# A transformer megakernel: TensorE's guard branch per round of scores instead of per block, first loads on another queue, a new order

**Trace summary.** How to read it: one execution, slowest core, us unless ns; L and a number is a source line. 1 busy time by engine, 2 the same in 40 slices (tenths; PEclk the granted TensorE clock), 3 DMA queues, 4 the chain that set the end, 5 groups by cost and what they waited for, 6 DMA issues and landing times.

```text
span 1127.9 us, 16434 instructions
## 1 busy us (share of the span) xinstructions
PE 1002.4 (89%) x5842; PEld 466.4 (41%) x5842; DVE 699.6 (62%) x1267; ACT 851.6 (76%) x1086; POOL 350.5 (31%) x318
## 2 busy tenths in 40 slices
PE   2898987997999789888988699889898998999998
PEld 1222234422632343234422253335224766656666
DVE  4213742576688358855877388737757989799200
ACT  0897995998789689887988499888997576663542
POOL 1000111123344134322433233333433646645300
PEclk8898998999899899978989899989998999999999
DMA  5863325147125232273225423441233122243020
GB/s 133 204 161 78 91 58 134 45 121 175 52 70 141 79 100 56 69 172 88 59 77 131 105 62 101 122 117 57 82 93 108 57 76 85 82 127 100 10 67 19
DMA packets 140091, 106.07 MB, mean 94 GB/s; under 512 B 91952, under 2 KB 107088, under 8 KB 139984
## 3 DMA queue, kind: packets, MB, share of 16 engines
q1 hardware_dynamic: 139840, 104.64, 34.6%
q10 hardware_dynamic: 144, 0.00, 0.0%
HBM read 75.25 MB, written 29.36 MB: 93 GB/s over the span
## 4 chain that ended last, share of the span: by engine, by line
PE 52%; issue 15%; ACT 13%; DVE 12%; POOL 4%; DMA 3%; SPq 2%; DVEq 0%; ACTq 0%; POOLq 0%
PE PS L1466 15%; PE PS L1498 9%; PE PS L1443 9%; ACT R L919 8%; PE PS L1625 4%; PE PS L1613 4%; DVE R L1266 2%; PE PS L1538 2%; DMA R<-VD 2%; DVE R L1257 2%; PE PS L1569 2%; ACT L891 2%; PE PS L1560 2%; POOL R L872 2%; DVE R L1091 1%
## 5 line engine op out<-in xcount | busy, mean ns | idle before, releaser
L919 ACT ACTIVATE R<-PS 128x1024 f32<-128x1024 f32 x512 | 487.1, 1039 | 112.4 <-PE PS L1443 110.1
L1466 PE MATMUL PS<-R 128*32 128x512 f32 x2048 | 305.6, 635 | 4.2 <-DVE R L1210 2.3
L872 POOL TENSOR_TENSOR R<-R 128x512 f32<-128x512 f32 x128 | 182.5, 1433 | 236.8 <-ACT R L994 144.2
L1443 PE MATMUL PS<-RA 32*128 32x512 f32 x1024 | 193.9, 517 | 68.9 <-issue 25.5
L1443 PEld LDWEIGHTS PS<-RA 32*128 32x128 f32 x1024 | 75.9, 189 | 304.4 <-ACT R L919 175.3
L1498 PE MATMUL PS<-RB,WR 128*128 128x512 f32 x640 | 184.3, 432 | 12.6 <-DVE R L1233 11.6
L1266 DVE TENSOR_TENSOR_SCAN R<-R 128x512 f32<-128x512 f32 x128 | 182.7, 1427 | 2.9
L891 ACT ACT_TABLE_LOAD x112 | 143.7, 1283 | 35.8 <-PE PS L1498 23.0
L1498 PEld LDWEIGHTS PS<-RB,WR 128*128 128x128 f32 x640 | 122.8, 198 | 78.7 <-issue 32.4
L1257 DVE TENSOR_TENSOR R<-R 128x512 f32<-128x512 f32 x128 | 110.8, 865 | 27.7 <-DMA R<-VD 20.6
L858 POOL TENSOR_TENSOR RB<-R,RB 128x512 fp32r<-128x512 f32 x48 | 70.5, 1471 | 164.5 <-DVE RB L1222 150.0
(11 more groups left out here) (123 smaller groups left out, 850.8 us busy)
## 6 DMA issues: line engine op xcount, KB each, us to landing
R<-VD SPq DMA_DIRECT2D x128, 256.0 KB
RA<-QD SPq DMA_DIRECT2D x64, 256.0 KB, 4.4
QD<-RA SPq DMA_DIRECT2D x56, 256.0 KB, 4.0
RA<-QD SPq DMA_DIRECT2D x64, 128.0 KB, 4.3
OD<-R SPq DMA_DIRECT2D x32, 256.0 KB, 2.1
R<-OD SPq DMA_DIRECT2D x128, 32.0 KB, 2.5
R<-in_Wa SPq DMA_DIRECT2D x12, 256.0 KB, 3.5
R<-in_Wb SPq DMA_DIRECT2D x12, 256.0 KB, 4.2
```

Source lines behind the costliest of these rows:

```text
L872: pool.tensor_tensor(st, st, Qc, ALU.mult).then_inc(S["qh"], 1)
L919: act.activation(PR[u % 4], bank(2 * s, 1024), ACT.Exp, scale=SC).then_inc(S["exp"], 1)
L1443: op = pe.matmul(bank(2 * s + h), exact(KS[k][p:p + 32, 128 * j:128 * j + 128]), exact(QS[k][p:p + 32, :]), start=True, stop=not guarded[0])
L1466: op = pe.matmul(bank(ob)[c:c + 32, :], VAF[b % 2][:, at:at + 32], PR[u % 4][:, 512 * h:512 * h + 512], start=(j == 0), stop=(j == 7), til ...
```

**Starting point.**

- time, median of 3: 1120.33 us
- profiled execution, its own time: 1129.73 us
- its span: 1127.9 us
- TensorE (PE) busy: 1002.4 us (89%)
- ScalarE (ACT) busy: 851.6 us (76%)
- VectorE (DVE) busy: 699.6 us (62%)
- GpSimd (POOL) busy: 350.5 us (31%)
- DMA: 106.07 MB, 94 GB/s
- L919, exponentials on ScalarE: 512 of 1039 ns, 487.1 us
- L1443, scores on TensorE: 1024 matmuls, 4 in a round
- mean granted TensorE clock: 0.949 of full speed

**Computes.**

```python
x = x + attn(layernorm(x))
...
Q = x @ wq + bq
K = x @ wk + bk
V = x @ wv + bv
Q = Q.reshape(B * H, S, D)
K = K.reshape(B * H, S, D)
V = V.reshape(B * H, S, D)
scores = jnp.einsum('bqd,bkd->bqk', Q, K) / jnp.sqrt(jnp.float32(D))
attn = jax.nn.softmax(scores, axis=-1)
ctx = jnp.einsum('bqk,bkd->bqd', attn, V)
```

**Patch.** TensorE's program is no longer played twice for each block. A step "guard" reads the flag into a register and has four conditional pieces for the maxima. Each of the 256 rounds of scores then chooses by that register between its plain and its guarded form, and all else on TensorE stands once. The loads of bv and of blocks 1 to 7 of x are issued by ScalarE instead of SyncE, and bv has a semaphore of its own, so that Q and K wait only for wA and bA. Block 0's stores of Q and K are cut into 1 + 3 quarters, as before 1 + 1 + 2, and the first pair is loaded right after the first quarter. The counts that others wait for are adjusted. ORDER is another string of the same steps.

```diff
@@ Plan.start
         self.add("keep", 0, 0, 0, 1)
-        for w in (1, 0):
-            self.add("keep", 0, w, 1, 2)
         self.add("load_pair", 0)
         for w in (1, 0):
-            self.add("keep", 0, w, 2, 4)
+            self.add("keep", 0, w, 1, 4)
@@ SyncE
-            load_x(0)
+            sp.dma_start(xblock(0), x_v[:, 0:4, :]).then_inc(S["x_in0"], 16)
             sp.dma_start(wA[:, :, :], io["wA"]).then_inc(S["small_in"], 16)
             sp.dma_start(bA[:, :], io["bA"]).then_inc(S["small_in"], 16)
-            for c in range(2):
-                sp.dma_start(bv2[64 * c:64 * c + 64, :, :],
-                             bass.AP(io["bv"].tensor, 8 * c, [[0, 64], [16, 8], [1, 8]])).then_inc(S["small_in"], 16)
-            for b in range(1, NBLK):
-                load_x(b)
@@ ScalarE
+            for c in range(2):
+                act.dma_start(bv2[64 * c:64 * c + 64, :, :],
+                              bass.AP(io["bv"].tensor, 8 * c, [[0, 64], [16, 8], [1, 8]])).then_inc(S["bv_in"], 16)
+            act.dma_start(gsel[:, :], io["gsel"]).then_inc(S["ones"], 16)
+            for b in range(1, NBLK):
+                act.dma_start(xblock(b), x_v[:, 4 * b:4 * b + 4, :]).then_inc(S["x_in%d" % b], 16)
...
-            act.dma_start(gsel[:, :], io["gsel"]).then_inc(S["ones"], 16)
@@ TensorE
             def split(b, w, bk):
-                need.wait_ge("small_in", 64)
+                need.wait_ge("small_in", 32)
...
+            def guard(b):
+                need.wait_ge("flag", b + 1)
+                pe.reg_load(flag_reg, flags[0:1, b:b + 1])
+                for piece in range(4):
+                    with pe.If_eq(flag_reg, 1):
+                        inner = need.inner()
+                        for n in range(16 * piece, 16 * piece + 16):
+                            maxima(inner, b, n)
...
+                def product(s, gg, stop):
                     for h in range(2):
                         p = 32 * (2 * h + gg)
                         op = pe.matmul(bank(2 * s + h), exact(KS[k][p:p + 32, 128 * j:128 * j + 128]),
-                                  exact(QS[k][p:p + 32, :]), start=True, stop=not guarded[0])
+                                       exact(QS[k][p:p + 32, :]), start=True, stop=stop)
+                    return op
+
+                with pe.If_eq(flag_reg, 1):
+                    inner = need.inner()
+                    inner.wait_ge("pair_in%d" % k, 64 * (pr // 3 + 1))
+                    inner.wait_ge("ones", 18)
+                    for s, gg in slots:
+                        room_in(inner, s)
+                        product(s, gg, False)
...
+                with pe.Else():
+                    need.wait_ge("pair_in%d" % k, 64 * (pr // 3 + 1))
+                    for s, gg in slots:
+                        room_in(need, s)
+                        product(s, gg, True).then_inc(S["scores"], 1)
...
-            play(0, begins[0])
-            for b in range(NBLK):
-                need.wait_ge("flag", b + 1)
-                pe.reg_load(flag_reg, flags[0:1, b:b + 1])
-                met, held = dict(need.met), dict(emptied)
-                with pe.If_eq(flag_reg, 1):
-                    guarded[0] = True
-                    maxima(b)
-                    play(begins[b], ends[b])
-                need.met, guarded[0] = met, False
-                emptied.clear()
-                emptied.update(held)
-                with pe.Else():
-                    play(begins[b], ends[b])
-            play(ends[-1], len(order))
+            for name, *at in order:
+                if name in does:
+                    does[name](*at)
```

More of the change, by code:

```diff
@@ L25 @@
 ORDER = (
[L26 to L40, removed]
@@ L41 @@
-    "sstbssdtsbssdsbdrtddrrbdsssssrbdsssddssststddbsrsrdpdsptdsspsrsppptdsrssdsddptdssdsdtrdrrsdszstdsddt"
-    "rssddsddssszdsdstsddrdssddsrdrrsdszsssdstddtsssdsdrsrstdsrdssrsdsddsdddtsdtdssdssrdsdsdsrddtddsdsdss"
-    "tdddstdddttddtdddtdddttddddtddddttddtdtdttztzzdddddddddddddddddddddddddddddddddddddddddddddddddddddd"
+    "xxxxxwxxxxxxqxqxqxxlxxxxxxxxwxxwqxxxxxxxxwxwxxxxxqxxwxxqwxxxfxxxxfxxlxxlxxxxxwxxwxxwxlxwxfxxqfwaxwxx"
+    "xxxwxxxxxxxxxwxaawwxxxwaxwwxxqxxwxlafxxxxxxxxxaqxxwxxaxxxwfxbxxwxqbxbbxqbxxfxxbxbbxxxxxlbbxxbqlbbbbb"
@@ new lines @@
+    "xbqlxbbbbxbxxxxbfxpxbxbxxppxxxarparxxprpapxxxxxxxssrxasalxraxxxxqxaxxpsssxqbxxsbbxbxxrsqsxxxxsxssssx"
+    "xxxxsqxxbsxbbxssbxqxrxxxrxssxlxsxrxsrbssxslxflqsxfsfbbxbxsbbxsbbbsxsfxbrrxxsbrassbbsxsrbxbxsssxaxxsx"
+    "axxsxsxssxbrxaxbxaxaxqpxrxpalrxsqpsxsxssrxbxspxppxxqxssssxspxsxsrbxbbbbxxsssfxrxbxrqbxqsxfbxxrsxxbbs"
+    "bssssstbbsxxsbxxxxxxrbrrtsssxxxbbstsllsbxsftblbsrxsxxbxxxbfqsxaxxssxsrsbrxxxxxxxarxxxsfsasxtrxxxsxsx"
+    "xxassxsbxslsssxrxpqsrpxxxsqrxsrsxtatpxpsxxxxfaxsxpxxqtqxxxpssasxxspxqxxxxsblqxxtbsbsxbbbtbblrbsrxxxx"
@@ new lines @@
+    "xrfstssrslxsxssbsxtstxbbstbbsbbsxbxtbrbrxfrssstxssxbsbsxtasxsbrxbxsassaxxxxxbxsaraxrtsssbxxaxrfsxptp"
+    "xsrxsxsxxsxastxsqxbtxqxxtsspsrrqxbsbsxbsxrsxsxxxpxlfrxbqspbpssxsxxpsxbsbxxsxsqxrlssxrqxsbrsxrxxsssxt"
+    "xxxxlxxsttlxxsbxfbsxsbbbsbbfxbsrxxtxbbsxrrxsssssrsbssbssssxtratxbsxxbxsxxrsxxssasbaxbxrrlxpxxxxsxxps"
+    "txsssxsasaxxfxrtxxsraxsfxrxqxxaxpxqrsbpsxxxsxxtxpxpsxxqssxqbxsxsxqsxxbxlbptxblbbbxssxxrxbxrxslxxstxs"
+    "tbssbbsrbsbxsrxtsbsffxssxbxsbtxxrtssrbxsbbssabsrxrxsbsxxbxtxxsxsbtxstxssrxssfsxrxxxaatrxrxsbxppxssxt"
@@ new lines @@
+    "xslsxxxsxxassaxxpstsrxxxsrpsxfsxxxrxssrxsxppxasssxtxsaxpxsssxtrxxtrxsrsrsssxbssxtxxxxxtfztsbbfbzbbsb"
+    "bdsbdadtssbzbbbsraaddbbbbsdartszdtdsssbsbdarrbsdsssbdabsdssdrdbdadtzbssdrsdrstdddbtdsbddsrddssspssds"
+    "zdsrbbtddspsdrdbdrspdsddpbsdbppdsrdbbsssptddbssdssrdrdsbstsbbdsrbdssdssbtsdbrdbstdbssdtsdrsrssrbssbt"
+    "brbssdsssbbtssdtsdbrdrdssrsddbstsssdsrsssdppddstsdrdptdrrsdssdtdsrdddpsspdddtptsststsdpsdssrrssddddd"
+    "sdtdsrzsssssdtrsstsdtsrzddsrssdtddsdddsdrssrtsdstsszdsdsrsrsrsssdsrdddddsddsssssdddsrssddtsdddrssddt"
@@ L44 @@
+    "ddssdsdtddtddddttddddttddtddtddddtdttdtdtttzdzdddddzdddddddddddddddddddddddddddddddddddddddddddddddd"
     "ddddd"
@@ L468 @@
 v_ps va qk_out0 q_out k_out pair_in0 pair_in1 pair_in2 pad0 pad1 ones scores exp pv ctx_copied ctx_out ctx_in0 ctx_in1 ctx proj_ps
-y_sum y_bias x1 xt2_ps xt2 w_in w_split w_max w_flag small_in late_in ident
+y_sum y_bias x1 xt2_ps xt2 w_in w_split w_max w_flag small_in bv_in late_in ident
 hi lo lo_pool gate_ps up_ps tanh gated gated_up hid_ps gelu down_ps x2 xt3_ps xt3 s_scaled
@@ L659, in _ @@
             flag = sp.alloc_register("flag_sp")
-            def load_x(b):
-                sp.dma_start(xblock(b), x_v[:, 4 * b:4 * b + 4, :]).then_inc(S["x_in%d" % b], 16)
-            load_x(0)
+            sp.dma_start(xblock(0), x_v[:, 0:4, :]).then_inc(S["x_in0"], 16)
             sp.dma_start(wA[:, :, :], io["wA"]).then_inc(S["small_in"], 16)
             sp.dma_start(bA[:, :], io["bA"]).then_inc(S["small_in"], 16)
-            for c in range(2):
-                sp.dma_start(bv2[64 * c:64 * c + 64, :, :],
-                             bass.AP(io["bv"].tensor, 8 * c, [[0, 64], [16, 8], [1, 8]])).then_inc(S["small_in"], 16)
-            for b in range(1, NBLK):
-                load_x(b)
             def kept(b, n, w):
@@ L687, in load_pair @@
                 b, i4, k = n // 4, n % 4, n % 3
-                need.wait_ge(kept(b, i4, 1), 128 + 64 * b)
+                need.wait_ge(kept(b, i4, 1), 64 + 64 * b if n else 128)
                 if n >= 3:
@@ L691, in load_pair @@
                 keys(n, k, "pair_in%d" % k)
-                need.wait_ge(kept(b, i4, 0), 128 + 64 * b)
+                need.wait_ge(kept(b, i4, 0), 64 + 64 * b if n else 128)
                 queries(n, k, "pair_in%d" % k)
@@ L725, in guard @@
                         inner.wait_ge("pair_in%d" % ((4 * b + n) % 3), 64 * ((4 * b + n) // 3 + 1))
-                    inner.wait_ge("k_out", 128 + 64 * b)
-                    inner.wait_ge("q_out", 128 + 64 * b)
+                    inner.wait_ge("k_out", 64 + 64 * b)
+                    inner.wait_ge("q_out", 64 + 64 * b)
                     inner.wait_ge(g_dve, 48)
@@ L786, in zone_begin @@
                 need.wait_ge("pv", 512)
-                need.wait_ge("q_out", 128 + 64 * 7)
-                need.wait_ge("k_out", 128 + 64 * 7)
+                need.wait_ge("q_out", 64 * NBLK)
+                need.wait_ge("k_out", 64 * NBLK)
             def load_zone(n):
@@ L1109, in split @@
                 if b:
-                    need.wait_ge("k_out" if w else "q_out", 64 + 64 * b)
+                    need.wait_ge("k_out" if w else "q_out", 64 * b)
                     need.wait_ge("qk_out0", 128)
@@ L1119, in values @@
                 need.wait_ge("v_ps", b + 1)
-                need.wait_ge("small_in", 64)
+                need.wait_ge("bv_in", 32)
                 need.wait_ge("pad%d" % (b % 2), 1)
@@ L1364, in _ @@
             ternary = pe.alloc_register("ternary_pe")
-            emptied, guarded = {}, [False]
+            emptied = {}
```

(51 more changed lines are left out.)

**Predicted.** From 31 to 846 us attention was taken to bind, with ScalarE's exponentials and TensorE both near full. Sum: 1120.3 - 25.5 (block branches) - 2.5 (start) + 12 (new branches) = 1104 us, range 1088 to 1124.

**Outcome.** New time over old: 0.9609, so faster.

The kernel after takes 1079.16 us (median of 4 executions, 1077.42 to 1080.35) beside 1121.33 us of the kernel before on the same chip: ratio 0.9609, 95% interval 0.9569 to 0.9648, 42 us faster. The forecast was 1104 us, with a range down to 1088.

The account below looks back on a forecast made before the run.

Parts of the forecast that it names:

- The block branches: TensorE before the first scores of blocks 1 to 7: seven idle stretches on issue vanish, 25.5 us off.
- The price of the 256 new branches: TensorE, one branch per round of scores: mostly hidden behind weighing matmuls, 0.05 us each, 12 us added.
- The rival of the forecast: TensorE's rounds: each pays the whole 0.25 us, 64 us, kernel 1156 us; slower by over 1% had 0.13.
- The start: First projection no longer waiting for bv, first pair's loads behind eight stores instead of sixteen: 2.5 us off in all.
- a few microseconds either way: New order of the steps: may move the time a few microseconds either way, with no term in the sum.
- a lower clock for a fuller TensorE: TensorE: when fuller it may be granted a lower clock; no size given.

**Why the prediction was wrong.**

The cause of the 42 us is double: another order of the same work, and branches over a few instructions in place of branches over a whole block. The new order of the work alone made the kernel 30 us faster (ratio 0.9735), and the branches per round alone 24 us (0.9782). Together with the loads they make 42 to 44, less than the sum, and the traces show an overlap of that size: the new order alone already cuts TensorE's waits on issue ahead of the scores from 25.5 to 14.5 us. Put on last, with all else changed, the order is worth 17 us.

- **The block branches: right.** The forecast took off the 25.5 us that TensorE sat idle ahead of the first scores of seven blocks. With the branches per round alone the kernel took 1099.69 us instead of 1121.65, and these waits fell to 6.4 us. The Trainium skill, "Runtime: NRT & Kernel Launch", section "Instruction fetch mechanics", says that a taken branch to a target outside the instructions already fetched waits for a DMA to fetch them. The trace agrees as to the wait: 5.36 us from block 1's flag to its first scores with the branch over a whole block's copy, 2.06 us with short ones, and 2.2 to 3.1 us at each of five blocks whose flags had been written long before, of which one wait of 1.75 us is left. In each of the seven idle stretches of the kernel before, the DMA queues that the profile marks as instruction moved at least one packet, 10 in 25.5 us, where the whole execution has 107 in 1127.9 us; in the three stretches that are left with the short branches they moved none. The profile doesn't say to which engine these instructions went.
- **The price of the 256 new branches: the right sign, too much.** The forecast charged 12 us. With the branch of each round left out, the changed kernel took 1074.67 us instead of 1079.16, so all 256 cost 4 us, which the intervals don't tell from nothing. The rival of the forecast, 0.25 us for each and 64 us in all, is out by a factor of about 15. The 0.25 us had been read from idle time of weight loads, which stand behind matmuls that are still running; the matmuls there had no waits on issue, and that was the better sign. The Trainium skill, "Advanced Engine Details and Errata", section "Control Flow Timing", has about 108 ns for a compare-and-branch; in this kernel 17 ns a branch remain visible.
- **The start: too small in the trace, and of little weight in time.** The forecast had 2.5 us for the first loads on another queue and eight stores fewer ahead of the first pair's loads, as it let these loads wait 4 us for the landing of the eighth store. They are issued 1.3 us after it (19.43, with the eight issues over at 18.15), and the first scores start 6.2 us earlier (25.28, not 31.45). Of this, 2 us can be chance: with the branches alone, loads and stores as before, they started at 29.38. In time the loads and stores add 2 us to the branches alone (ratios 0.9763 and 0.9782), which can't be told from none.
- **The step that failed: the new order, "a few microseconds either way", with a lower clock for a fuller TensorE.** The forecast put the order at nothing in its sum, and gave no reason from the trace. With all of the change but the old order the kernel took 1098.21 us, 6 us below the forecast and inside its range; the new order took it to 1079.16, below the range. The order alone brought 30 us, and the clock went up. Under it TensorE's busy time for the same 5842 matmuls fell from 1002.4 to 976.2 us and the mean granted clock rose from 0.949 to 0.970. In blocks 4 and 5 the old order had 0.91 and 0.90, the new one 1.00. The time at 1.2 GHz instead of 2.4, estimated as 2 x (1 - clock) x span, went from 115 to 65 us; half of the 50 us is 25, close to the 26.2 us by which busy time fell. The trace before is of an execution 8 us longer than the median, though. Over seven executions with the old order and four with the new one the mean clock went from 0.955 to 0.970, by which the same estimate gives 100 to 65 us, so that the clock accounts for about 17 of the 30 us, by estimate, and shorter waits for the rest. By the Trainium skill, "TensorE: Matmul & The Clock Gate", section "HAM oscillation", waits of TensorE let its clock be throttled again, and a throttled stretch costs half its length. The trace agrees on both: after the 5.56 us wait at block 1 the clock was 0.58 from 98.2 to 105.0 us (the row below: stretch, length, busy time of TensorE, its weight loads, VectorE, ScalarE and GpSimd, clock, DMA share, GB/s), and busy time fell by 26.2 us for 50 us less at 1.2 GHz.

```profile
98.20:105.00 6.80, 6.77 (x36) 1.43 (x36) 3.56 (x12) 4.68 (x5) 0.24 (x1) 0.58 0.11 42
```

Why the new order has this effect is shown only in part. After its reduction of a block's maxima GpSimd mostly does nothing for 7 to 8 us. In the old order two of the eight stood where TensorE soon needed GpSimd, which gave waits of 5.92 and 7.78 us, the first with a clock of 0.51 behind it. With these reductions replaced by a small multiplication, the kernel before fell by 24 us and the changed one by 13, so placing them better would be worth 11 us, which is no more than the uncertainty of that difference. The traces don't bear it out either: TensorE's waits for GpSimd are 15.7 us in sum before the change and 15.3 after it, only the longest fell, from 7.8 to 4.4 us. Even without these reductions the change brings 32 us. Which steps of the new order keep TensorE fed in blocks 4 and 5 stays open.

**What to carry to other kernels.**

A branch is priced by how far it jumps and by what is queued ahead of it: here a branch over a block's work left TensorE idle for 2 to 7 us, and one over a few instructions, behind running matmuls, cost about 17 ns or less. A new order of the same work is not a side matter where TensorE runs near full: a wait can be paid once as idle time and again as a lower clock, so count the stretches below full clock and forecast them as a term of their own. Subtracting busy time for the same number of matmuls tells the second payment from the first, if both traces are of typical executions; the granted clock of every execution is the check.

**What the runs showed of the hardware.**

- The partition_all_reduce of a block's maxima is recorded with 0.37 us, but in the kernel before GpSimd does nothing for 7.1 to 7.8 us behind it at six of the eight, and for 5.9 to 10.5 us ahead of it at four, with no wait shown. With a small tensor_scalar in its place GpSimd has no waits on issue of this size left, and the kernel before is 24 us faster.
- TensorE's granted clock rose from a mean of 0.952 over seven executions to 0.962 over four through an edit on GpSimd alone, which left all of TensorE's instructions as they were.
- 256 compare-and-branches on TensorE, each behind running matmuls, cost 4 us in a kernel of 1079 us, if anything.
